# Where the raw expert weights lie, when they are loaded, and when the query copies may begin, in an eight-core attention and mixture-of-experts kernel

## The chip, the cores and the metric

The kernel is one program that runs on all eight cores of one Trainium2 chip. The time is device time in microseconds, of the slowest core. A core has TensorE (PE, with its weight loads as PEld), VectorE (DVE), ScalarE (ACT), GpSimd (POOL), and SyncE (SP), which here only issues transfers.

## The reference, cut to what matters

A batch of 32 sequences of 128 rows and width 128 goes through four blocks, each added to x. Every core has four sequences.

```
x = x + attention_A(layernorm(x), ctx)      # one head, only the top 32 scores of a row
x = x + ffn_B(layernorm(x))                 # 64 units, each a small 16-wide relu net
x = x + tanh(gate) * attention_C(layernorm(x), ctx)   # 16 heads of 64, softmax over 128 keys
x = x + moe_D(layernorm(x))                 # 8 experts of 128 -> 512 -> 128, top 2 gates

moe_D:  g = softmax(x @ Wg + bg), all but the two largest set to 0, divided by their sum
        h = gelu(x @ W1[e] + b1[e]);  y = sum over e of g[e] * (h @ W2[e] + b2[e])
```

## The kernel before, in words

All of a core's data stays on chip: x as 128 partitions by 4 sequences of 128 columns. Each engine has its own instruction list, written out by hand, and semaphores tie the lists together. There are four stages, A to D, one for each block.

**The experts' weights.** Stage D multiplies in fp16, so each fp32 expert matrix is turned into two fp16 ones, a high and a low part. POOL does this in `split_expert` (line 286): four `tensor_scalar` operations and two `tensor_tensor` operations for an expert, the first two in place on the raw weights. It increments the semaphore `e_split` at the end of an expert. POOL's list (lines 306 to 333) is: the bias of stage A added to x; expert 0; the bias of stage B added to x; experts 1 and 2; `boC`; a wait until the norm of stage C has written all of `xn`; expert 3; then the 16 softmax normalizations of stage C (line 330); then experts 4 to 7.

**Where the raw weights lie.** `raw` (line 105) puts the raw weights of experts 0 to 2 into `qT`, the tile that later holds the queries of stage C. Experts 3 to 7 lie in `w1raw` and `w2raw`. Since the queries overwrite that place, nobody may write `qT` before the splits of experts 0 to 2 are done. ACT waits for `e_split >= 3` in `copy_q` (line 800); DVE waits, ahead of its first query copy, for `e_split >= 4` (line 1106) and again for 3 (line 1107).

**The loads.** SP issues all transfers on one queue (lines 240 to 266). Six go out at once: x, wa, ctxT, cols, rows, wk. Then SP waits for the first two sequences' attention weights of stage A (`a_p`), issues expert 0 and wv, waits for the first update of x, issues expert 1, waits for the norm of stage B, issues expert 2 and wq, waits twice in stage B (`b_r`, `b_g`), and issues the rest around these waits. An expert is two transfers of 256 KB; wk, wv, wq and wo are 512 KB each.

**The start of stage C.** While stages A and B run, PE fills its gaps with the key and value projections (`fill`, 16 of them), which ACT copies out. Then, at lines 634 to 648, PE projects the queries of sequences 0 and 1 in eight chunks (line 470), two PSUM banks in turn, so chunk 2 must wait for the copy of chunk 0. DVE copies chunks 0, 1, 6 and 7 (`copy_q0`, line 1056), ACT chunks 2 to 5 (`copy_q`, line 802). The first scores (line 501) follow chunk 5. DVE takes their row maxima (`maxima`, line 1037), ACT the exponentials (line 810), DVE the reciprocals (line 1045), POOL the normalization, and PE transposes the result and multiplies it by the values.

**Stage D** starts on PE with `layer1(0)` (line 547), and the last operation ahead of the stores is a `combine` on DVE (line 1198). `layer1` waits for `e_split` of its expert.

Of the kernel before, what the change touches and what calls it, by code (L numbers as in the profile page):

```python
# [26 lines left out]
P = 128  # L27
B = 32
J = B // CORES
# [4 lines left out]
JP = J // 2  # L34
# [4 lines left out]
PE_H = INNER - DVE_H  # L39
UNITS = 2 * J  # L40
E, HID = 8, 512
# [37 lines left out]
def build(nc, t, out):  # L79
    with ExitStack() as ctx:  # L80
        def sb(name, shape, dt=F32):
            return ctx.enter_context(nc.sbuf_tensor(name, shape, dt))

        def sem(name):
            return ctx.enter_context(nc.semaphore(name))

        def blk(a, j, n=1):
            return a[:, P * j:P * (j + n)]
# [10 lines left out]
        wv = sb("wv_sb", [P, CH * P])  # L99
        wo = sb("wo_sb", [P, CH, P])  # L100
        qT = sb("qT", [P, CH, N])
        IN_QT = 3
        w1raw = sb("w1raw", [P, E - IN_QT, HID])
        w2raw = sb("w2raw", [P, E - IN_QT, HID])
        raw = [(qT[:, e, :], qT[:, e + IN_QT, :]) if e < IN_QT else (w1raw[:, e - IN_QT, :], w2raw[:, e - IN_QT, :])
               for e in range(E)]
        ident = blk(wa, A_ID)

        stats = sb("stats", [P, J, 6])
# [74 lines left out]
        def bank(b):  # L184
            return ps[:, b, :]

        def pair(a, p):
# [14 lines left out]
        ld_x, ld_ctx, ld_wa, ld_rows, ld_cols, ld_b2e, ld_wk, ld_wv, ld_wq, ld_wo = map(sem, (  # L202
            "ld_x", "ld_ctx", "ld_wa", "ld_rows", "ld_cols", "ld_b2e", "ld_wk", "ld_wv", "ld_wq", "ld_wo"))
        ld_e = [sem(f"ld_e{e}") for e in range(E)]
# [4 lines left out]
        var_ok, std_ok, xn_ok, turned, xT_ok = map(sem, ("var_ok", "std_ok", "xn_ok", "turned", "xT_ok"))  # L209
# [3 lines left out]
        a_max, a_neg, a_exp, a_p, a_t, a_tc, a_o, x_a = map(sem, ("a_max", "a_neg", "a_exp", "a_p", "a_t", "a_tc", "a_o", "x_a"))  # L213

        b_c1, b_diag, b_s, b_r, b_mac, b_g, b_o, bias_b, x_b = map(sem, (
            "b_c1", "b_diag", "b_s", "b_r", "b_mac", "b_g", "b_o", "bias_b", "x_b"))
# [5 lines left out]
        e_split, d_hi, d_lo, d_x32, d_lg, d_lgs, d_gap, d_tanh, d_gate, d_gt, d_gtc, d_b2, d_b2a = map(sem, (  # L222
            "e_split", "d_hi", "d_lo", "d_x32", "d_lg", "d_lgs", "d_gap", "d_tanh", "d_gate", "d_gt", "d_gtc", "d_b2",
            "d_b2a"))
# [3 lines left out]

            return blk(bank(L1[0] if s == STEPS - 1 and i else L2[s % 2]), i)

        E_A, E_B, E_C = 1, IN_QT, IN_QT + 1
        NF = CH + 2 * J
        NORM_D = 3

# [3 lines left out]
        @block.sync  # L238
        def _(sp):
            sp.dma_start(x[:, :], t["x"]).then_inc(ld_x, 16)  # L240
            sp.dma_start(wa[:, :], t["wa"]).then_inc(ld_wa, 16)
            sp.dma_start(ctxT[:, :], t["ctxT"]).then_inc(ld_ctx, 16)
            sp.dma_start(cols[:, :], t["cols"]).then_inc(ld_cols, 16)
            sp.dma_start(rows[:, :], t["rows"]).then_inc(ld_rows, 16)
            sp.dma_start(wk[:, :], t["wk"]).then_inc(ld_wk, 16)

            def load_expert(e):
                sp.dma_start(raw[e][0], t["w1"][e]).then_inc(ld_e[e], 16)
                sp.dma_start(raw[e][1], t["w2"][e]).then_inc(ld_e[e], 16)

            sp.wait_ge(a_p, JP)
            load_expert(0)
            sp.dma_start(wv[:, :], t["wv"]).then_inc(ld_wv, 16)
            sp.wait_ge(x_a, JP)
            load_expert(1)
            sp.wait_ge(xn_ok, 2 * J)
            load_expert(2)
            sp.dma_start(wq[:, :], t["wq"]).then_inc(ld_wq, 16)
            sp.wait_ge(b_r, PE_H // 2)
            load_expert(3)  # L260
            load_expert(4)
            sp.wait_ge(b_g, 1)
            for e in range(5, E):
                load_expert(e)
            sp.dma_start(wo[:, :, :], t["wo"]).then_inc(ld_wo, 16)
            sp.dma_start(b2e[:, :], t["b2e"]).then_inc(ld_b2e, 16)
            for j in range(J):

                sp.wait_ge(d_comb, JP * (E * (j // JP) + E - 1) + j % JP + 1)
                sp.dma_start(out[:, P * j:P * (j + 1)], blk(acc, j)).then_inc(stored, 16)  # L270
            sp.wait_ge(stored, 16 * J)


        @block.gpsimd
        def _(pool):
            own = Own(pool, pool_own)
            pool.memset(eps[:, 0:1], LN_EPS)
            pool.memset(eps[:, 1:2], LN_EPS * LN_EPS).then_inc(eps_ok, 1)
            pool.wait_ge(ld_wa, 16)
            pool.wait_ge(ld_cols, 16)  # L280
            pool.tensor_tensor(diag[:, :, :], ident.unsqueeze(1).to_broadcast([P, PE_H, P]),
                               cols[:, C_W2:C_W2 + PE_H].unsqueeze(2).to_broadcast([P, PE_H, P]),
                               ALU.mult).then_inc(b_diag, 1)


            def split_expert(e):
                w1, w2 = raw[e]
                pool.wait_ge(ld_e[e], 32)
                one = own.did(pool.tensor_scalar(w1, w1, float(W1SCALE), 0.0, ALU.mult, ALU.add))
                two = own.did(pool.tensor_scalar(w2, w2, float(W2SCALE), 0.0, ALU.mult, ALU.add))  # L290
                own.after(one)
                three = own.did(pool.tensor_scalar(w1hi[:, e, :], w1, 1.0, 0.0, ALU.mult, ALU.add))
                own.after(two)
                four = own.did(pool.tensor_scalar(w2hi[:, e, :], w2, 1.0, 0.0, ALU.mult, ALU.add))
                own.after(three)
                pool.tensor_tensor(w1lo[:, e, :], w1, w1hi[:, e, :], ALU.subtract)
                own.after(four)
                pool.tensor_tensor(w2lo[:, e, :], w2, w2hi[:, e, :], ALU.subtract).then_inc(e_split, 1)

            def add_bias(bias, normed, mark):  # L300

                pool.wait_ge(xn_ok, normed)
                xv = x[:, :].rearrange("p (j d) -> p j d", j=J)
                pool.tensor_tensor(xv, xv, bias.unsqueeze(1).to_broadcast([P, J, P]), ALU.add).then_inc(mark, 1)

            pool.wait_ge(ld_rows, 16)
            pool.wait_ge(a_wvo, 1)
            own.did(pool.tensor_tensor(boA[:, :], blk(wvo, 1), blk(rows, R_BO), ALU.add))
            own.after()
            add_bias(boA[:, :], J, bias_a)  # L310
            for e in range(E_A):
                split_expert(e)

            add_bias(blk(rows, R_BOUT), 2 * J, bias_b)
            for e in range(E_A, E_B):
                split_expert(e)
            pool.wait_ge(tg_ok, 1)
            own.did(pool.tensor_scalar(boC[:, :], blk(rows, R_BC), tgate[:, 0:1], 0.0, ALU.mult, ALU.add))

            pool.wait_ge(xn_ok, 3 * J)  # L320
            for e in range(E_B, E_C):
                split_expert(e)
            for u in range(2 * UNITS):
                if u == 4:
                    own.after()
                    add_bias(boC[:, :], 3 * J, bias_c)

                pool.wait_ge(c_rec, u + 1)
                pv = pr[:, u % 4, :].rearrange("p (a n) -> p a n", n=P)
                pool.tensor_tensor(pv, pv, prec[:, u % 4, :].unsqueeze(2).to_broadcast([P, 4, P]),  # L330
                                   ALU.mult).then_inc(c_norm, 1)
            for e in range(E_C, E):
                split_expert(e)
# [351 lines left out]
        def _(act):  # L685
# [109 lines left out]


            def copy_q(c):
                if c == 2:

                    act.wait_ge(e_split, IN_QT)  # L800
                act.wait_ge(q_mm, c + 1)
                act.activation(qT[:, c, 0:HALF], bank(FILL[c % 2])[:, 0:HALF], ACT.Copy, scale=-SCALE_C).then_inc(q_copy, 1)

# [23 lines left out]
            for c in range(2, CH - 2):  # L827
                copy_q(c)
                if c == 3:
                    copy_x_c(1)  # L830
# [50 lines left out]
        def _(dve):  # L881
# [116 lines left out]
            for k in range(DVE_H):  # L998
# [3 lines left out]
                w2 = cols[:, C_W2 + h:C_W2 + h + 1]  # L1002
# [51 lines left out]
            def copy_q0(c):  # L1054
                dve.wait_ge(q_mm, c + 1)
                dve.tensor_scalar(qT[:, c, 0:HALF], bank(FILL[c % 2])[:, 0:HALF], -SCALE_C, None, ALU.mult).then_inc(q_copy0, 1)  # L1056
# [46 lines left out]
                    next(steps, None)  # L1103


            dve.wait_ge(e_split, E // 2)
            dve.wait_ge(e_split, IN_QT)
            copy_q0(0)
            copy_q0(1)
            maxima(0)  # L1110
# [215 lines left out]
```

## Time and profile before

| | before |
|---|---|
| median of 3 runs | 149.12 us (148.98 to 160.44) |
| the profiled execution's own time | 149.53 us |
| its span, slowest core (core 6) | 147.8 us; the cores' spans are 144.4 to 147.8 |
| PE busy | 125.9 us, 85% |
| DVE busy | 104.4 us, 71% |
| ACT busy | 102.0 us, 69% |
| POOL busy | 65.8 us, 45% |
| moved by DMA | 8.07 MB, mean 55 GB/s |

The span runs from the first to the last instruction of a core; the time of the execution is a little longer. All times below are microseconds from the start of a core's span, unless marked ns. A PE duration is a model for its end, since matmuls are pipelined; starts are measured. The granted clock of PE is given as a share of 2.4 GHz: 1.00, or 0.50, which is 1.2 GHz.

### The profile page before, as it was taken

How to read it: one execution, taken by the hardware profiler on the slowest of the kernel's cores; microseconds unless marked ns; L12 is line 12 of the kernel's file. 1: busy time of each engine (PE TensorE's matmuls, PEld its weight loads, DVE VectorE, ACT ScalarE, POOL GpSimd, SP SyncE). 2: the span in 40 equal slices, each digit the busy share in tenths (PEclk: the TensorE clock that was granted, in tenths of full speed). 3: DMA queues.
4: the chain of work that ended last, by engine and by line, in shares of the span. 5: the costliest groups of instructions: out<-in, count | busy, mean ns of one | idle time of the engine just before them, and what ended most of it. 6: DMA issues, size and time to landing. Idle time of an engine off the chain costs nothing.

```text
span 147.8 us, 3217 instructions; the slowest of 8 cores (144.4 to 147.8 us)
## 1 busy us (share of the span) xinstructions
PE 125.9 (85%) x1136; PEld 97.1 (66%) x1136; DVE 104.4 (71%) x308; ACT 102.0 (69%) x290; POOL 65.8 (45%) x76
## 2 busy tenths in 40 slices
PE   0199989979942999999999779997949999999993
PEld 0067444456322668778878668986838899989993
DVE  0776995495722059955777998599999997776584
ACT  4147997594660548478877478899771898997960
POOL 0060419699365005763543348999998000000000
PEclk9999999999997589999999999999995999999999
DMA  4940295267992000000000000000000000100001
GB/s 107 238 150 0 42 232 154 59 232 209 234 328 82 0 0 0 0 7 0 7 2 0 0 4 0 0 4 0 0 0 4 2 0 4 36 4 2 0 4 36
DMA packets 4208, 8.07 MB, mean 55 GB/s; under 512 B 600, under 2 KB 1120, under 8 KB 4192
## 3 DMA queue, kind: packets, MB, share of 16 engines
q1 hardware_dynamic: 4192, 7.86, 18.9%
q8 instruction: 9, 0.15, 0.4%
q14 instruction: 7, 0.06, 0.1%
HBM read 7.60 MB, written 0.26 MB: 53 GB/s over the span
## 4 chain that ended last, share of the span: by engine, by line
PE 54%; DVE 18%; ACT 12%; issue 5%; DMA 4%; POOL 4%; SPq 1%; DVEq 0%
ACT pr L810 5%; PE ps L591 4%; PE ps L593 4%; PE ps L592 4%; DMA ctxT_sb<-ctxT 4%; PE ps L501 4%; PE ps L547 4%; PE ps L548 3%; PE ps L549 3%; PE ps L443 3%; PE ps L470 3%; PE ps L362 3%; PE ps L542 3%; DVE kT L1182 3%; PE ps L480 3%
## 5 line engine op out<-in xcount | busy, mean ns | idle before, releaser
L810 ACT ACTIVATE pr<-ps,nmax 128x128 f32<-128x128 f32 x64 | 22.7, 378 | 10.6 <-DVE nmax L1037 10.6
L330 POOL TENSOR_TENSOR pr<-pr,prec 128x512 f32<-128x512 f32 x16 | 16.7, 1042 | 26.0 <-DVE prec L1045 25.9
L859 ACT ACTIVATE kT<-ps,cols_sb 128x256 f32<-128x256 f32 x44 | 17.5, 475 | 5.8 <-PE ps L549 5.5
L591 PE MATMUL ps<-w2hi,kT 128*128 128x128 f16 x88 | 16.0, 224 | 3.1 <-DVE vA L1198 2.1
L547 PE MATMUL ps<-xhi,w1hi 128*128 128x256 f16 x64 | 17.9, 279 | 0.0
L548 PE MATMUL ps<-xlo,w1hi 128*128 128x256 f16 x64 | 17.9, 279 | 0.0
L549 PE MATMUL ps<-xhi,w1lo 128*128 128x256 f16 x64 | 17.7, 277 | 0.0
L593 PE MATMUL ps<-w2hi,kT 128*128 128x128 f16 x88 | 16.1, 225 | 0.0
L592 PE MATMUL ps<-w2lo,kT 128*128 128x128 f16 x88 | 16.1, 225 | 0.0
L1182 DVE TENSOR_TENSOR kT<-kT 128x1024 f16<-128x1024 f32 x10 | 12.7, 1269 | 4.0 <-ACT kT L873 3.9
L1037 DVE TENSOR_REDUCE nmax<-ps 128x4 f32<-128x512 f32 x16 | 10.6, 680 | 6.2 <-PE ps L501 6.2
L810 ACT ACTIVATION_READ_ACCUMULATOR pr<-ps,nmax 128x1 f32 x64 | 13.9, 216 | 0.0
L873 ACT ACTIVATE kT<-kT 128x1024 f16<-128x1024 f32 x11 | 11.6, 1054 | 0.9 <-ACT kT L859 0.4
L512 PE MATMUL ps<-wa_sb,pr 128*128 128x128 f32 x64 | 10.3, 283 | 2.3 <-POOL pr L330 2.3
L591 PEld LDWEIGHTS ps<-w2hi,kT 128*128 128x128 f16 x88 | 8.9, 101 | 4.2 <-ACT vC L873 2.3
L1052 DVE COPY pts<-ps 128x512 f32<-128x512 f32 x16 | 10.8, 678 | 0.4 <-PE ps L512 0.3
L470 PE MATMUL ps<-x,wq_sb 128*128 128x256 f32 x16 | 6.5, 548 | 4.6 <-DVE qT L1056 4.6
L501 PE MATMUL ps<-kT,qT 64*128 64x128 f32 x128 | 10.2, 304 | 0.0
L512 PEld LDWEIGHTS ps<-wa_sb,pr 128*128 128x128 f32 x64 | 6.9, 140 | 4.7 <-POOL pr L330 3.8
L501 PEld LDWEIGHTS ps<-kT,qT 64*128 64x128 f32 x128 | 8.6, 204 | 2.2 <-issue 2.2
L343 PE MATMUL ps<-wa_sb,xn 128*128 128x128 f32 x16 | 4.0, 329 | 6.4 <-DMA wa_sb<-wa 6.2
L1198 DVE SCALAR_TENSOR_TENSOR vA<-ps,gw,vA 128x128 f32<-128x128 f32 x28 | 8.5, 343 | 0.7 <-PE ps L593 0.7
(151 smaller groups left out, 347.4 us busy)
## 6 DMA issues: line engine op xcount, KB each, us to landing
qT<-w SPq DMA_DIRECT2D x6, 256.0 KB, 3.1
w1raw<-w SPq DMA_DIRECT2D x5, 256.0 KB, 4.7
w2raw<-w SPq DMA_DIRECT2D x5, 256.0 KB, 5.6
wk_sb<-wk SPq DMA_DIRECT2D x1, 512.0 KB, 7.4
wv_sb<-wv SPq DMA_DIRECT2D x1, 512.0 KB, 5.5
wq_sb<-wq SPq DMA_DIRECT2D x1, 512.0 KB, 4.4
wo_sb<-wo SPq DMA_DIRECT2D x1, 512.0 KB, 7.4
wa_sb<-wa SPq DMA_DIRECT2D x1, 384.0 KB, 4.9
```

The source lines that it names most:

```text
L330: pool.tensor_tensor(pv, pv, prec[:, u % 4, :].unsqueeze(2).to_broadcast([P, 4, P]), ALU.mult).then_inc(c_norm, 1)
L501: ins = pe.matmul(blk(bank(2 * (n % 2) + e), a), qT[r, 4 * g + a, P * j:P * (j + 1)], kT[r, 4 * g + a, P * j:P * (j + 1)], start=True, sto ...
L512: ins = pe.transpose(blk(bank(PT[u % 2]), a), blk(pr[:, u % 4, :], a), ident)
L547: pe.matmul(dst, wh, ah, start=True, stop=False)
L548: pe.matmul(dst, wh, al, start=False, stop=False)
L549: return pe.matmul(dst, wl, ah, start=False, stop=True)
L591: pe.matmul(result(s, i), hh, w2hi[:, e, w], start=(c == 0), stop=False)
L592: pe.matmul(result(s, i), hh, w2lo[:, e, w], start=False, stop=False)
L593: ins = pe.matmul(result(s, i), hl, w2hi[:, e, w], start=False, stop=(c == HC - 1))
L810: ins = act.activation(blk(pr[:, u % 4, :], a), blk(bank(u % 4), a), ACT.Exp, scale=-1.0, bias=nmax[:, u % 4, a:a + 1], accum_out=psums[:, ...
L859: act.activation(hid[s % 3][:, c, :], bank(L1[c])[:, 0:HALF], ACT.Gelu, scale=1.0 / W1SCALE, bias=cols[:, C_MB1 + k:C_MB1 + k + 1]).then_i ...
L1182: dve.tensor_tensor(hlo[s % 3], hid[s % 3], hhi[s % 3], ALU.subtract).then_inc(d_hlo, 1)
```

## The change

The raw weights of all eight experts get their own places in `w1raw` and `w2raw`; `qT` holds only queries. The waits of ACT and DVE for `e_split` ahead of the query copies go, the one for four experts among them. SP issues wv right behind wk, waits once (for `a_p`, as before), and then issues everything else with no further wait: experts 0 to 2, wq, experts 3 to 5, wo, experts 6 and 7, b2e. POOL's list and its order stay as they are.

```
-        IN_QT = 3
-        w1raw = sb("w1raw", [P, E - IN_QT, HID])
-        w2raw = sb("w2raw", [P, E - IN_QT, HID])
-        raw = [(qT[:, e, :], qT[:, e + IN_QT, :]) if e < IN_QT else (...)
-               for e in range(E)]
+        w1raw = sb("w1raw", [P, E, HID])
+        w2raw = sb("w2raw", [P, E, HID])
...
+            sp.dma_start(wv[:, :], t["wv"]).then_inc(ld_wv, 16)
             sp.wait_ge(a_p, JP)
             load_expert(0)
-            sp.dma_start(wv[:, :], t["wv"]).then_inc(ld_wv, 16)
-            sp.wait_ge(x_a, JP)
-            load_expert(1)
-            sp.wait_ge(xn_ok, 2 * J)
-            load_expert(2)
+            for e in range(1, 3):
+                load_expert(e)
             sp.dma_start(wq[:, :], t["wq"]).then_inc(ld_wq, 16)
-            sp.wait_ge(b_r, PE_H // 2)
-            load_expert(3)
-            load_expert(4)
-            sp.wait_ge(b_g, 1)
-            for e in range(5, E):
+            for e in range(3, 6):
                 load_expert(e)
             sp.dma_start(wo[:, :, :], t["wo"]).then_inc(ld_wo, 16)
+            for e in range(6, E):
+                load_expert(e)
...
             def copy_q(c):
-                if c == 2:
-                    act.wait_ge(e_split, IN_QT)
                 act.wait_ge(q_mm, c + 1)
...
-            dve.wait_ge(e_split, E // 2)
-            dve.wait_ge(e_split, IN_QT)
             copy_q0(0)
```

## Rows read from the trace of the kernel before

**Rows 1.** Cores: span in us and mean granted clock.
```profile
core 5: 146.9 us, clock 0.988
core 6: 147.8 us, clock 0.965
```
**Rows 2.** Waits of core 6: us in total, times, longest.
```profile
DVE qT L1056 <- POOL w2lo L298: 4.7, 1, 4.7
```
**Rows 3.** Timeline of POOL, core 6: start, duration, operation, [idle before it <-releaser].
```profile
21.54 0.62 POOL L289 TENSOR_SCALAR qT<-qT 128x512 f32<-128x512 f32 x1 [4.45 <-DMA qT<-w]
...
27.38 1.27 POOL L304 TENSOR_TENSOR x_res<-x_res,rows_sb 128x512 f32<-128x512 f32 x1 [1.23 <-DVE xn L911]
...
41.90 0.62 POOL L289 TENSOR_SCALAR w1raw<-w1raw 128x512 f32<-128x512 f32 x1 [3.74 <-DVE xn L911]
...
45.34 1.16 POOL L298 TENSOR_TENSOR w2lo<-w2raw,w2hi 128x512 f16<-128x512 f32 x1
56.22 2.13 POOL L330 TENSOR_TENSOR pr<-pr,prec 128x512 f32<-128x512 f32 x2 [9.72 <-DVE prec L1045]
```
**Rows 4.** Timeline of PE, DVE and ACT, core 6, around the queries.
```profile
40.75 1.43 PE L470 MATMUL ps<-x,wq_sb 128*128 128x256 f32 x4
...
41.22 0.60 DVE L911 TENSOR_SCALAR xn<-x_res,mv,rstd 128x128 f32<-128x128 f32 x2
...
42.02 0.38 PE L343 MATMUL ps<-wa_sb,xn 128*128 128x128 f32 x2
42.74 0.20 ACT L688 ACTIVATE scrap<-eps 128x1 f32<-128x1 f32 x1
...
47.01 3.83 PE L470 MATMUL ps<-x,wq_sb 128*128 128x256 f32 x8 [4.61 <-DVE qT L1056]
48.33 0.38 ACT L802 ACTIVATE qT<-ps 128x256 f32<-128x256 f32 x1 [5.38 <-PE ps L470]
...
52.88 0.69 DVE L1037 TENSOR_REDUCE nmax<-ps 128x4 f32<-128x512 f32 x1 [5.59 <-PE ps L501]
```
**Rows 5.** Stretches of core 6: length, PE busy (instructions), granted clock, DMA share, GB/s.
```profile
41.90:46.50 4.60, 0.50 (x4) 0.98 0.69 258
47.00:52.80 5.80, 5.79 (x25) 0.50 0.00 0
```
**Rows 6.** Timeline of core 0, the same place.
```profile
45.26 3.42 PE L470 MATMUL ps<-x,wq_sb 128*128 128x256 f32 x8 [4.61 <-DVE qT L1056]
...
49.80 0.69 DVE L1037 TENSOR_REDUCE nmax<-ps 128x4 f32<-128x512 f32 x1 [4.27 <-PE ps L501]
```
**Rows 7.** Core 5: its first queries (timeline), then by line: ns min/median/max, first to last start.
```profile
41.10 1.43 PE L470 MATMUL ps<-x,wq_sb 128*128 128x256 f32 x4
...
L1037 DVE TENSOR_REDUCE nmax<-ps x16: 659/679/692, 52.2 to 84.2; 128x4 f32<-128x512 f32 x16
L547 PE MATMUL ps<-xhi,w1hi x64: 269/273/273, 90.1 to 139.7; 128*128 128x256 f16 x64
L1198 DVE SCALAR_TENSOR_TENSOR vA<-ps,gw,vA x28: 336/343/351, 109.1 to 144.6; 128x128 f32<-128x128 f32 x28
```
**Rows 8.** The same of core 6.
```profile
L547 PE MATMUL ps<-xhi,w1hi x64: 269/273/421, 90.9 to 140.6; 128*128 128x256 f16 x64
L1198 DVE SCALAR_TENSOR_TENSOR vA<-ps,gw,vA x28: 332/343/351, 110.0 to 145.4; 128x128 f32<-128x128 f32 x28
```
**Rows 9.** Timeline of core 6: SP's issue of expert 0, first uses of earlier loads.
```profile
6.17 0.69 PE L343 MATMUL ps<-wa_sb,xn 128*128 128x128 f32 x2 [6.17 <-DMA wa_sb<-wa]
7.64 1.22 PE L370 MATMUL ps<-ctxT_sb,wa_sb 128*128 128x256 f32 x2 [0.78 <-DMA ctxT_sb<-ctxT]
...
16.60 0.33 SPq L248 DMA_DIRECT2D qT<-w  x1
```
**Rows 10.** Timeline of core 6: DVE beside POOL operations.
```profile
25.14 1.35 DVE L911 TENSOR_SCALAR xn<-x_res,mv,rstd 128x128 f32<-128x128 f32 x2
...
57.72 0.68 DVE L1060 TENSOR_SCALAR qT<-ps 128x512 f32<-128x512 f32 x1
```

More of the change, by code:

```diff
@@ L101, in build @@
         qT = sb("qT", [P, CH, N])
-        IN_QT = 3
-        w1raw = sb("w1raw", [P, E - IN_QT, HID])
-        w2raw = sb("w2raw", [P, E - IN_QT, HID])
-        raw = [(qT[:, e, :], qT[:, e + IN_QT, :]) if e < IN_QT else (w1raw[:, e - IN_QT, :], w2raw[:, e - IN_QT, :])
-               for e in range(E)]
+        w1raw = sb("w1raw", [P, E, HID])
+        w2raw = sb("w2raw", [P, E, HID])
         ident = blk(wa, A_ID)
@@ L229, in result @@
             return blk(bank(L1[0] if s == STEPS - 1 and i else L2[s % 2]), i)
-        E_A, E_B, E_C = 1, IN_QT, IN_QT + 1
+        E_A, E_B, E_C = 1, 3, 4
         NF = CH + 2 * J
@@ L247, in load_expert @@
             def load_expert(e):
-                sp.dma_start(raw[e][0], t["w1"][e]).then_inc(ld_e[e], 16)
-                sp.dma_start(raw[e][1], t["w2"][e]).then_inc(ld_e[e], 16)
+                sp.dma_start(w1raw[:, e, :], t["w1"][e]).then_inc(ld_e[e], 16)
+                sp.dma_start(w2raw[:, e, :], t["w2"][e]).then_inc(ld_e[e], 16)
+            sp.dma_start(wv[:, :], t["wv"]).then_inc(ld_wv, 16)
             sp.wait_ge(a_p, JP)
             load_expert(0)
-            sp.dma_start(wv[:, :], t["wv"]).then_inc(ld_wv, 16)
-            sp.wait_ge(x_a, JP)
-            load_expert(1)
-            sp.wait_ge(xn_ok, 2 * J)
-            load_expert(2)
-            sp.dma_start(wq[:, :], t["wq"]).then_inc(ld_wq, 16)
-            sp.wait_ge(b_r, PE_H // 2)
-            load_expert(3)
-            load_expert(4)
-            sp.wait_ge(b_g, 1)
-            for e in range(5, E):
+            for e in range(1, 3):
+                load_expert(e)
+            sp.dma_start(wq[:, :], t["wq"]).then_inc(ld_wq, 16)
+            for e in range(3, 6):
                 load_expert(e)
             sp.dma_start(wo[:, :, :], t["wo"]).then_inc(ld_wo, 16)
+            for e in range(6, E):
+                load_expert(e)
             sp.dma_start(b2e[:, :], t["b2e"]).then_inc(ld_b2e, 16)
@@ L286, in split_expert @@
             def split_expert(e):
-                w1, w2 = raw[e]
+                w1, w2 = w1raw[:, e, :], w2raw[:, e, :]
                 pool.wait_ge(ld_e[e], 32)
```

## The prediction

> **What bounds the kernel now.** I first read the spans of the cores: the slowest is core 6, and core 5 is 0.9 us behind it [rows 1]. They differ in the clock, and that will matter. In the list of waits the long one of POOL is off the path, and the row to see is [rows 2]: DVE waits 4.7 us for a split operation of POOL before its first query copy. PE then waits 4.61 us for that copy, and ACT 5.38 for PE [rows 4]. So all three engines stand still at once, which no other wait of the list shows.
>
> The timelines say why. POOL is through with expert 2 by 41.90 - 3.74 = 38.16 [rows 3], but may begin expert 3 only when `xn` is written, at 41.90, and ends it at 45.34 + 1.16 = 46.50. DVE's wait asks for four experts, so it includes this one. PE has done query chunks 0 and 1 from 40.75 and turned `xn` at 42.02 [rows 4]; chunk 2 starts at 47.01. The stall costs a second time: in 41.90 to 46.50 PE is busy for 0.50 us, and behind it, in 47.00 to 52.80, its granted clock is 0.50, that is 1.2 GHz, while it is busy for 5.79 of 5.80 us [rows 5].
>
> **What follows is carried rigidly.** From the first maxima to the first `layer1` it takes 90.1 - 52.2 = 37.9 us on core 5 [rows 7] and 90.9 - 52.9 = 38.0 on core 6 [rows 4, 8]. From there to the last combine it is 144.6 - 90.1 = 54.5 on core 5 [rows 7] and 145.4 - 90.9 = 54.5 on core 6 [rows 8]. Core 6 has some matmuls of 421 ns in that last part, so it met the low clock again there, where core 5's longest took 273; the length is the same all the same. So what the first maxima gain, the end gains. The stage C loop starts from them, and POOL's late splits (experts 4 to 7) stand behind the sixteenth normalization, so they move with it.
>
> **Part 1: the waits ahead of the query copies go.** I lay the new start of stage C out for core 6, all terms from [rows 4]:
> - DVE ends `xn` at 41.22 + 0.60 = 41.82 and now copies chunk 0 at once. ACT's copy of this shape takes 0.38, DVE's of twice the columns 0.68 [rows 10]; with 0.45, nearer to the first, it ends at 42.27.
> - PE ends the turn of `xn` at 42.02 + 0.38 = 42.40; that now comes later than the copy, so chunk 2 starts at 42.40 rather than 47.01. That is 4.6 us.
> - ACT's table load for the exponential ends with 42.74 + 0.20 = 42.94. At half clock ACT's first copy came 48.33 - 47.01 = 1.32 behind the start of chunk 2; at full clock half of that, 0.66, gives 43.06. The table load just stays hidden; it would cost if PE were any faster.
> - From chunk 2 to the first maxima: 52.88 - 47.01 = 5.87 at half clock. Halved in whole it is 2.94, the lower bound. The upper bound without a fall of the clock is core 0, whose clock rose earlier: 49.80 - 45.26 = 4.54 [rows 6]. Part of it is copies by ACT, which do not scale: PE's part is four chunks and sixteen score matmuls, ACT's the two copies of 0.38 and one of x between chunks 3 and 4. I lay them in a row: first result 0.66, two copies 0.38 each until chunk 5 may start (1.42), chunk 5 some 0.5, scores some 1.1, together 3.0, with 0.3 for what a semaphore costs between them: 3.3. It is near the lower bound, as it should be, since the half-clock stretch was all PE.
>
> The first maxima come at 42.40 + 3.3 = 45.7, so 7.2 us earlier than 52.88; bounds 45.3 to 46.9. From the first query it is 45.7 - 40.75 = 4.95. Core 5 has its first maxima at 52.2 [rows 7]. Its first query starts at 41.10, so by the same 4.95 its new first maxima come at 46.05, a gain of 6.15; it had less of the low clock to lose (11.1 from first query to first maxima, core 6 12.1).
>
> **Part 2: wv first, the rest in one burst.** SP issues wv as the seventh transfer. On this queue transfers land in the order of issue: wa is there at 6.17, ctxT at 7.64 [rows 9]. So wv delays none of those, and I cost it at nothing; if it took their bandwidth, every core would start later by what it takes from ctxT, at most some 1 us. Expert 0 is issued at 16.60 as before and used at 21.54 [rows 3, 9], now without wv beside it: nothing, since POOL then waits 1.23 for `xn` in any case. Then 4.7 MB more stand in the queue (14 expert transfers of 256 KB, wq, wo). Expert 0 took 21.54 - 16.60 = 4.94 us for 0.52 MB; if each further 0.52 MB took as long, expert 1 would be there at 26.5 (needed 27.38 + 1.27 = 28.65, behind the bias), expert 2 at 31.4 (a split of 4.6 later, 33.2), wq at 36.4 (40.75), expert 3 at 41.3 (41.90) [rows 3, 4]. Even at this slow pace nothing is late, and the queue has moved 258 GB/s [rows 5], over twice as much. SP has nothing else to do until the stores, so a longer issue there holds nobody up. Cost nothing; gain nothing either, since no load is waited for later than expert 0.
>
> **Part 3: DVE and POOL now overlap.** Expert 3's split (41.90 to 46.50) had DVE idle beside it. Now the copies and first maxima run there. Rows show both outcomes: `xn` of stage B took 1.35 for two operations at 25.14, while POOL ended expert 0's split (it ran to 27.38 - 1.23 = 26.15), against 0.60 [rows 3, 4, 10]; the query copy at 57.72 took 0.68 beside POOL's normalizations of 56.22 to 58.35 [rows 3, 10]. The copies read PSUM, as that one does, so I take nothing. The upper bound is one POOL operation of 0.62 ahead of each of two copies and of 1.16 ahead of another, 2.4 us. The Trainium skill (SBUF — State Buffer, § Who interferes with whom) says that DVE and GpSimd share one pair of SBUF ports, held as an exclusive lock for a whole instruction, and this speaks against the change wherever a query copy takes that pair; by it alone the sum would be up to those 2.4 us worse, while the row at 57.72 says that copies out of PSUM stay out of it. In the other direction, POOL being slowed: expert 3 ends at 46.50, the first normalization was at 56.22, 3.3 behind the first maxima, so now at 49.0. That cover is 2.5 us.
>
> **Sum.** Core 6: 7.2, plus 0.1 for the start of the loop at full clock (38.0 against 37.9), 147.8 - 7.3 = 140.5. Core 5: 146.9 - 6.15 = 140.75, now the slowest. The execution took 149.53 for a span of 147.8; so 140.75 + 1.75 = 142.5. Its own time is 0.4 above the median of the runs shown, which gives 142.1; I forecast 142.3. Changes under 2%, about 3 us, are what a measurement here can hardly tell from none.
>
> **Rivals.**
> - **The clock falls all the same**, or DVE is locked out as in part 3. The start of stage C then takes 5.87 from chunk 2, first maxima at 48.3, and the gain on core 5 is some 3.5 to 4: about 144.8. For: there are still short gaps between chunks. Against: PE's idle 4.6 us, the only such gap ahead of the fall, is gone. With the lock the same figure comes out. 0.17.
> - **A new wait takes the place** of the old one: POOL late for the first normalization, or the loop bound by something I read as following. Past the 2.5 us of cover each us of POOL counts in full; a gain of 1 to 3: 146 to 148. Against it stand the equal lengths of [rows 7, 8]. 0.08.
> - **Slower: expert 0 lands with the burst.** If the queue shared its bandwidth among all it holds, expert 0 would come last instead of first. 5.2 MB at the 258 GB/s of [rows 5] would put it at 36.9. From its landing POOL has some 20 us of work until the first normalization (a split 4.6, the bias 1.27, three more splits 13.8, and `boC`), due at 49.0. A landing behind 36.2 eats the whole gain; at 40 that is 11 us late, and the kernel takes some 153. Against it is the order in which the first six landed [rows 9]. 0.05.
> - **More than forecast**: the loads out of the way and halves all round, under 141: 0.05.
> - My forecast, 141 to 143.8: 0.65.
>
> Faster by over 2% means under 146.1: forecast, first rival and the gain beyond it, 0.87. Within: 0.08. Slower: 0.05. The range takes in the bounds of part 1 (45.3 to 46.9) and the first rival: 140.8 to 145.2.
>
> **What would show it.** On core 5 or 6: no wait of DVE on POOL's split; the first copy some 1.1 behind the first query; first maxima 5.0 behind it; clock 1.00 from 40 to 50; expert 3's split of 4.6 to 5.5 in length beside it; 37.9 and 54.5 unchanged. POOL's first wait for a load should end no later than 21.5. A first maxima more than 6.5 behind the first query refutes part 1, a clock of 0.50 there its second half; a POOL wait for an expert's load behind 25 refutes part 2.

## The result, and the profile after

The changed kernel takes 142.43 us (median of 4 runs, 141.98 to 142.76) against 149.44 of before on the same chip, a ratio of 0.954 with a 95% interval of 0.949 to 0.959. The forecast was 142.3. Run once more, beside other experiments, it took 142.12, ratio 0.954 (0.951 to 0.958). In some runs of any of these kernels the time is some per cent longer, mostly with a lower clock on one die, and the ratios leave those runs out.

The spans of the cores, with the slowest of now:

```profile
core 6: 138.3 us, clock 0.988
core 7: 140.9 us, clock 1.000
```

It was 147.8 for core 6 and 146.9 for core 5 [rows 1]; the sum had 140.75 for the slowest. Which core is slowest changes from run to run: in this profile it is the one whose first query starts last. Core 7 has it at 41.30, where core 6 of before had it at 40.75 [rows 4].

The start of stage C on core 7, from the timeline (start, duration, engine, line, operation, idle before it and its releaser); line 336 is 343 of before, 463 is 470, 1046 is 1056, 1027 is 1037, 282 is 289, 291 is 298, 323 is 330:

```profile
41.30 1.43 PE L463 MATMUL ps<-x,wq_sb 128*128 128x256 f32 x4
...
42.29 0.91 DVE L1046 TENSOR_SCALAR qT<-ps 128x256 f32<-128x256 f32 x2
...
42.57 0.38 PE L336 MATMUL ps<-wa_sb,xn 128*128 128x128 f32 x2
...
42.79 2.33 PE L463 MATMUL ps<-x,wq_sb 128*128 128x256 f32 x8
...
43.29 0.20 ACT L681 ACTIVATE scrap<-eps 128x1 f32<-128x1 f32 x1
43.49 0.88 ACT L792 ACTIVATE qT<-ps 128x256 f32<-128x256 f32 x2
...
46.24 0.69 DVE L1027 TENSOR_REDUCE nmax<-ps 128x4 f32<-128x512 f32 x1 [3.05 <-PE ps L494]
```

From the first query to the first copy it is 0.99, to chunk 2 1.49, to the first maxima 4.94, and this last length is 4.94 or 4.95 on all eight cores. Before, from the first query to the first maxima, it was 12.1 on core 6 and 11.1 on core 5 [rows 4, 7]. The four chunks that took 3.83 at half clock take 2.33. The same stretches by window (length, busy time and instructions of PE, PEld, DVE, ACT and POOL, granted clock, DMA share, GB/s):

```profile
42.40:47.10 4.70, 4.70 (x32) 3.08 (x30) 1.58 (x4) 3.10 (x8) 4.60 (x6) 1.00 0.00 0
47.10:52.00 4.90, 4.72 (x34) 3.64 (x34) 4.23 (x10) 4.38 (x25) 2.08 (x2) 1.00 0.00 0
```

Beside [rows 5] this shows both halves of the gain: PE busy 4.70 of 4.70 where it was 0.50 of 4.60, and a clock of 1.00 behind it where it was 0.50. The DMA columns are 0 there now, for the loads are through by 39 (the 40 slices of the profile's page read 184, 267, 281, 296, 349 and 122 GB/s from 17.6 to 38.7, then 0).

POOL, core 7:

```profile
22.09 0.62 POOL L282 TENSOR_SCALAR w1raw<-w1raw 128x512 f32<-128x512 f32 x1 [4.32 <-DMA w2raw<-w]
...
27.93 1.26 POOL L297 TENSOR_TENSOR x_res<-x_res,rows_sb 128x512 f32<-128x512 f32 x1 [1.24 <-DVE xn L901]
...
42.45 0.62 POOL L282 TENSOR_SCALAR w1raw<-w1raw 128x512 f32<-128x512 f32 x1 [3.77 <-DVE xn L901]
...
45.90 1.16 POOL L291 TENSOR_TENSOR w2lo<-w2raw,w2hi 128x512 f16<-128x512 f32 x1
49.44 2.12 POOL L323 TENSOR_TENSOR pr<-pr,prec 128x512 f32<-128x512 f32 x2 [2.38 <-DVE prec L1035]
```

Only expert 0 is waited for, as before. The split of expert 3 takes 4.61 beside the copies, and POOL's idle time ahead of the first normalization has shrunk from 9.72 [rows 3] to 2.38. The rest, by line, answers to [rows 7, 8]:

```profile
L1027 DVE TENSOR_REDUCE nmax<-ps x16: 661/680/692, 46.2 to 78.3; 128x4 f32<-128x512 f32 x16
L540 PE MATMUL ps<-xhi,w1hi x64: 269/273/273, 84.1 to 133.8; 128*128 128x256 f16 x64
L1186 DVE SCALAR_TENSOR_TENSOR vA<-ps,gw,vA x28: 334/342/352, 103.1 to 138.6; 128x128 f32<-128x128 f32 x28
```

84.1 - 46.2 = 37.9, and 138.6 - 84.1 = 54.5: nothing of the gain was given back.

### The profile page after: what moved, and what is told of

Read it like the earlier page. It is cut to its first block, busy times and chain, and to the rows that moved or that the text cites. A ratio compares the mean times of both kernels' runs of the same rounds, so it can differ in the third digit from the quotient of the medians.

```text
span 140.9 us, 3215 instructions; the slowest of 8 cores (138.0 to 140.9 us)
## 1 busy us (share of the span) xinstructions
PE 122.0 (87%) x1136; PEld 94.4 (67%) x1136; DVE 104.2 (74%) x308; ACT 101.7 (72%) x290; POOL 65.7 (47%) x76
## 4 chain that ended last, share of the span: by engine, by line
PE 59%; DVE 19%; ACT 9%; issue 5%; DMA 4%; POOL 1%; SPq 1%; DVEq 0%
PE ps L355 5%; ACT pr L800 5%; DMA ctxT_sb<-ctxT 4%; PE ps L584 4%; PE ps L586 4%; PE ps L585 4%; PE ps L352 4%; DVE kT L1170 4%; PE ps L436 3%; PE ps L540 3%; PE ps L494 3%; PE ps L541 3%; PE ps L542 3%; PE ps L535 3%; PE ps L473 3%
## 5 line engine op out<-in xcount | busy, mean ns | idle before, releaser
L584 PE MATMUL ps<-w2hi,kT 128*128 128x128 f16 x88 | 15.3, 219 | 3.1 <-DVE vA L1186 2.1
L540 PE MATMUL ps<-xhi,w1hi 128*128 128x256 f16 x64 | 17.4, 272 | 0.0
L541 PE MATMUL ps<-xlo,w1hi 128*128 128x256 f16 x64 | 17.4, 272 | 0.0
L586 PE MATMUL ps<-w2hi,kT 128*128 128x128 f16 x88 | 15.3, 219 | 0.0
L585 PE MATMUL ps<-w2lo,kT 128*128 128x128 f16 x88 | 15.3, 219 | 0.0
L291 POOL TENSOR_TENSOR w2lo<-w2raw,w2hi 128x512 f16<-128x512 f32 x8 | 10.3, 1289 | 0.0
L289 POOL TENSOR_TENSOR w1lo<-w1raw,w1hi 128x512 f16<-128x512 f32 x8 | 10.2, 1279 | 0.0
L336 PEld LDWEIGHTS ps<-wa_sb,xn 128*128 128x128 f32 x16 | 2.4, 159 | 11.3 <-DMA wa_sb<-wa 6.7
L282 POOL TENSOR_SCALAR w1raw<-w1raw 128x512 f32<-128x512 f32 x8 | 6.0, 751 | 8.1 <-DMA w2raw<-w 4.3
```

The costliest lines, as they stand in the source:

```text
L540: pe.matmul(dst, wh, ah, start=True, stop=False)
L541: pe.matmul(dst, wh, al, start=False, stop=False)
L584: pe.matmul(result(s, i), hh, w2hi[:, e, w], start=(c == 0), stop=False)
L585: pe.matmul(result(s, i), hh, w2lo[:, e, w], start=False, stop=False)
L586: ins = pe.matmul(result(s, i), hl, w2hi[:, e, w], start=False, stop=(c == HC - 1))
```

## The experiments

**one_wait: the kernel before, one line less.**

```
-            dve.wait_ge(e_split, E // 2)
             dve.wait_ge(e_split, IN_QT)
```

> The kernel before with one line less: DVE's wait for four split experts goes; its wait for three stays, the raw weights of experts 0 to 2 stay in qT, and all loads stay where they were. Theory (the wait on expert 3 is the whole change): expert 2 is split by 38.2, so the copies start as in the changed kernel; about 142.5, the same as the changed kernel. Rival (the own buffers or the earlier loads carry part): between 144 and 148.

142.31, ratio 0.955 (0.948 to 0.962). The raw weights still lie in qT and the loads still wait, and the whole gain is there. The wait that the shared buffer needs (three experts) was over by 38.2 in the kernel before [rows 3] and cost nothing; the wait for the fourth expert was the cost.

**old_loads: the changed kernel with SP's order of before.**

```
-            sp.dma_start(wv[:, :], t["wv"]).then_inc(ld_wv, 16)
             sp.wait_ge(a_p, JP)
             load_expert(0)
+            sp.dma_start(wv[:, :], t["wv"]).then_inc(ld_wv, 16)
+            sp.wait_ge(x_a, JP)
...
```

> The changed kernel with SP's order and waits of the kernel before (wv behind expert 0, four waits between the loads); buffers and copies as changed. Theory: the burst gives and costs nothing, 142.4 within 0.7. Rival (the burst takes bandwidth or delays code loading): faster by over 1 us. Rival (the burst helps by taking transfers out of the query phase): slower by over 1 us.

142.46, ratio 0.957 (0.951 to 0.963), against 142.43 and 142.12 for the changed kernel. The burst gives nothing and costs nothing that these runs could show.

**wait_back: the changed kernel with the wait for four experts.**

```
+            dve.wait_ge(e_split, E // 2)
             copy_q0(0)
```

> The changed kernel with DVE's wait for four split experts put back ahead of its first query copy. Theory: all of the gain goes, 149.4 within 1; a wait of 4.7 us of DVE on POOL and a clock of 0.50 from 47 to 51 or 54. Rival (other parts carry some of the gain): 144 to 148.

148.75, from a single run that counts, so there is no ratio. Its trace is that of before again. Waits of its core 6 (us in total, times, longest), and as windows the stretch from the split's end to the first maxima and the stall ahead of it:

```profile
DVE qT L1046 <- POOL w2lo L291: 4.7, 1, 4.7
PE ps L463 <- DVE qT L1046: 4.6, 1, 4.6
```

```profile
46.80:52.20 5.40, 4.91 (x25) 3.28 (x25) 0.76 (x2) 1.99 (x5) 0.00 (x0) 0.60 0.00 0
42.00:46.80 4.80, 0.69 (x4) 0.35 (x3) 0.10 (x1) 1.22 (x2) 4.59 (x6) 0.74 0.00 0
```

In the stall PE is busy for 0.69 us and the DMA share is 0.00, where it was 0.69 before [rows 5]. The clock falls all the same, so the loads beside the stall had no part in it. In this run the other parts of the change carry nothing that this wait doesn't take back.

**warm_stall: the stall kept, PE kept busy in it.** It prices the clock alone.

```
             turn_x(2, 1, bank(TURN[1]))
+            for _ in range(10):
+                pe.matmul(bank(ACCB)[:, 0:HALF], blk(wq, 0), pair(x32, 0), start=True, stop=True)
             queries(range(2, CH - 2))
```

> The kernel before, its stall kept, with ten more 128x256 fp32 matmuls on PE behind the turn of xn, into a PSUM bank that nobody reads (some 4.4 us of PE's work where it stood idle 4.6). Theory (the stall costs a second time by the clock): granted clock 1.00 from 40 to 55, first maxima 3.4 to 3.9 behind the end of expert 3's split instead of 5.0 to 6.4, wait of 4.7 us of DVE unchanged, and 147.0 to 148.0. Rival (the clock is not set by PE's idle time there): clock 0.50 as before, 149.4 or a little more.

147.65, ratio 0.990 (0.981 to 0.999). Core 3, first query to the end of the split, and from there to the first maxima:

```profile
41.30:47.10 5.80, 5.76 (x27) 4.57 (x26) 0.77 (x3) 2.20 (x4) 4.60 (x6) 1.00 0.75 275
47.10:51.10 4.00, 3.61 (x26) 2.42 (x26) 0.77 (x3) 1.94 (x5) 0.00 (x0) 1.00 0.00 0
```

DVE still waits 4.7 for POOL, and the clock stays at 1.00 there, on all eight cores. The first maxima come 4.0 behind the split's end, against 52.88 - 46.50 = 6.4 on core 6 of before [rows 3, 4] (I had expected 3.4 to 3.9). So the fall of the clock came from PE's idle time, and of the way from 149.1 to 142.3 it holds some 1.5 (0.2 to 2.8 by the interval), the stall itself the other 5.3. The traces give both parts with less noise. With the stall and the full clock, the first maxima come 9.75 us behind the first query on all eight cores; without the stall it is 4.94, so the stall alone is 4.8. The clock's part, from 4.0 up to what the cores of before took behind the split's end, is 1.1 (core 0) to 2.4 (cores 1, 6 and 7); on core 5, which started late and was nearly the slowest, it was 1.3. The kernel's time follows the slowest core, so it shows less than the 2.4.

**expert0_last, twice: the slow rival, given a price.**

```
             sp.wait_ge(a_p, JP)
-            load_expert(0)
             for e in range(1, 3):
...
                 load_expert(e)
+            load_expert(0)
             sp.dma_start(b2e[:, :], t["b2e"]).then_inc(ld_b2e, 16)
```

> The changed kernel with expert 0's two transfers issued last of the burst instead of first. It puts a price on the slow rival. Theory (transfers of a queue land in the order of issue; POOL has some 20 us of work from expert 0 to the first normalization): expert 0 lands near 37 to 38, the first normalization comes near 57.5 instead of 49.4, and the kernel takes 149 to 152. Rival (the queue shares its bandwidth among what it holds): expert 0 lands not much later than now, under 30, and the time is 142.4 within 1.

> The kernel with expert 0 issued last, once more, for a second profile. Theory: 151 to 152, 19.8 us from POOL's first split operation to its first normalization without a gap. Rival: the first profile's order (no gap on POOL) does not repeat.

153.41, ratio 1.023 (1.014 to 1.032), and 152.56, ratio 1.026 (1.015 to 1.036): slower than the kernel before, and whether by more than 2% stays open. Both medians lie above what I had expected (149 to 152, then 151 to 152). POOL of core 2 in the second:

```profile
38.01 0.62 POOL L282 TENSOR_SCALAR w1raw<-w1raw 128x512 f32<-128x512 f32 x1 [21.11 <-DMA w2raw<-w]
...
56.71 1.15 POOL L291 TENSOR_TENSOR w2lo<-w2raw,w2hi 128x512 f16<-128x512 f32 x1
58.89 2.13 POOL L323 TENSOR_TENSOR pr<-pr,prec 128x512 f32<-128x512 f32 x2 [1.02 <-DVE prec L1035]
```

POOL waits 21.11 us for expert 0 here. Issued first of the burst, expert 0 is used at 22.09 (core 7 of the changed kernel); issued last, at 38.01, some 16 us later. A queue that shared its bandwidth among all it holds would have brought it near the end of the burst (36.9 by the prediction) in both kernels, so that rival is out. POOL's work from there is 56.71 + 1.15 - 38.01 = 19.9 us, where the prediction counted some 20. The expectation put the first normalization at 57.5 with POOL as its bound; here it is 58.9, and POOL idles 1.02 ahead of it. DVE's update of x had waited 8.8 us for the late bias of stage B and PE 7.39 us for the norm behind it, and the clock was back at 0.50 for the queries, which the expectations had left out:

```profile
41.00:45.00 4.00, 0.00 (x0) 0.72 0.00 0
45.00:49.00 4.00, 2.07 (x4) 0.50 0.00 0
49.00:53.00 4.00, 4.00 (x11) 0.50 0.00 0
```

On core 7 of the same run POOL went from 36.34 to 56.16 without a gap. "No gap" thus held on that core and not on this one: on the eight cores POOL idles between 0 and 1.21 us ahead of the first normalization, so the two chains end almost together.

**pool_more: how much cover POOL has left.**

```
                 split_expert(e)
+            for k in range(4):
+                own.did(pool.tensor_tensor(w2lo[:, E_C + k, :], w2raw[:, E_B, :], w2hi[:, E_B, :], ALU.subtract))
```

> The changed kernel with four more tensor_tensor operations on POOL behind expert 3's split, 1.12 us apart, 4.5 us in all, on data that the later splits overwrite. Theory (POOL's idle 2.4 us ahead of the first normalization is its cover, and each us past it counts in full): first normalization 2.1 later, end 2.1 later, about 144.5. Rival (the loop catches up): under 143.3. Rival (no cover): 146.9.

144.08, ratio 0.970 (0.964 to 0.975), 2.0 above the changed kernel beside it. Core 0:

```profile
45.85 4.50 POOL L317 TENSOR_TENSOR w2lo<-w2raw,w2hi 128x512 f16<-128x512 f32 x4
50.30 2.04 POOL L325 TENSOR_TENSOR pr<-pr,prec 128x512 f32<-128x512 f32 x2
```

From the first maxima to the first `layer1` it now takes 39.9 to 40.0 us instead of 37.9, on all cores. So of 4.5 us of more work 2.4 were free and the rest counted in full. That is the cover of part 3.

**no_xn_wait: expert 3's split beside DVE's normalization.** Only this line goes:

```
-            pool.wait_ge(xn_ok, 3 * J)
             for e in range(E_B, E_C):
                 split_expert(e)
```

> The changed kernel without POOL's wait for xn ahead of expert 3's split, so that the split runs some 3.8 us earlier, beside DVE's statistics and normalization of stage C. Theory (a DVE tensor_scalar from SBUF to SBUF waits for a POOL operation, as at 25.14 before the change): xn is written 0.5 to 1.5 us later and the kernel is slower by as much, 143 to 144. Rival (the ports do not matter there): 142.4, POOL's idle time ahead of the first normalization grows from 2.4 to 6.

146.81, ratio 0.986 (0.980 to 0.992): 4.7 us above the changed kernel, three times the most that I had expected. From its core 4, DVE's pair that writes `xn`, POOL's first and last operation of the split, and PE's turn behind it; then the durations of all sixteen normalizing operations, ns min/median/max:

```profile
38.23 0.62 POOL L282 TENSOR_SCALAR w1raw<-w1raw 128x512 f32<-128x512 f32 x1
...
39.07 4.08 DVE L900 TENSOR_SCALAR xn<-x_res,mv,rstd 128x128 f32<-128x128 f32 x2
...
41.67 1.15 POOL L291 TENSOR_TENSOR w2lo<-w2raw,w2hi 128x512 f16<-128x512 f32 x1
42.95 0.59 PE L335 MATMUL ps<-wa_sb,xn 128*128 128x128 f32 x2 [3.22 <-DVE xn L900]
```

```profile
L900 DVE TENSOR_SCALAR xn<-x_res,mv,rstd x16: 319/343/3828, 5.4 to 112.5; 128x128 f32<-128x128 f32 x16
```

One operation took 3.83 us where the median is 0.34. It did not wait for one operation of POOL but for all of them, until 42.82; on every one of the eight cores one such operation took 3.6 to 3.8. Behind PE's idle 3.22 the low clock came back: core 4 takes 6.31 from its first query to its first maxima, not 4.94. Seven cores lost time this way; core 0, idle for 3.00, takes 5.06.

**no_xn_wait_gaps: the same, each operation of that one split waiting for the end of the one before.**

```
+                if gaps:
+                    own.after()
                 two = own.did(pool.tensor_scalar(w2, w2, float(W2SCALE), 0.0, ALU.mult, ALU.add))
-                own.after(one)
+                own.after(two if gaps else one)
...
```

> The kernel without POOL's wait for xn, and in expert 3's split alone each operation waits for the end of the one before. In the kernel without the gaps DVE's second normalization of a pair took until POOL's last split operation ended, 4.1 us for a pair that takes 0.60. Theory (DVE gets no turn as long as POOL's operations come back to back, and gets one in a gap): the pair takes under 1.8 us and the time is 142.5 to 144. Rival (the gaps change nothing, DVE waits until POOL has no work at all): 146.8 or more.

143.93, ratio 0.967 (0.960 to 0.975). POOL's operations now start 0.7 to 0.8 apart and DVE gets its turn in the gaps (core 0):

```profile
38.18 0.62 POOL L283 TENSOR_SCALAR w1raw<-w1raw 128x512 f32<-128x512 f32 x1
38.89 0.62 POOL L286 TENSOR_SCALAR w2raw<-w2raw 128x512 f32<-128x512 f32 x1
39.15 0.69 DVE L903 TENSOR_SCALAR xn<-x_res,mv,rstd 128x128 f32<-128x128 f32 x2
...
41.42 2.15 DVE L903 TENSOR_SCALAR xn<-x_res,mv,rstd 128x128 f32<-128x128 f32 x2
```

The first pair takes 0.69, the second, against the long `tensor_tensor` pair, 2.15 (I had expected under 1.8). So for this operation the price is set by the gaps: without one, it waits for the whole train; with them, for one operation at a time.

**spread_4: a version faster than both the kernel before and the changed one.** Expert 4's six operations move from behind the sixteenth normalization into POOL's idle time between normalizations 5 and 11 (`split_steps` is `split_expert` as a generator, one operation a step).

```
+            cur = {e: split_steps(e) for e in range(E_C, 5)}
+            spread = {4: (4,), 5: (4, 4), 6: (4,), 7: (4,), 9: (4,)}
             for u in range(2 * UNITS):
...
+                for e in spread.get(u, ()):
+                    next(cur[e])
-            for e in range(E_C, E):
+            for e in range(5, E):
```

> The changed kernel with expert 4's six split operations placed one or two at a time behind the softmax normalizations 5 to 8 and 10 of stage C, where POOL stands idle 0.8 to 1.3 us between two of them, instead of behind the sixteenth. Theory (stage D's DVE is held up by POOL's splits, and a split fewer there frees it earlier): stage C unchanged at 37.9, stage D 0.5 to 1.5 shorter than 55.2, about 141.2. Rival (stage D is bound elsewhere): 142.1. Rival (the normalizations come late behind the inserted operations): slower, up to 144.

139.12, ratio 0.936 (0.929 to 0.944). On core 2, the slowest:

```profile
L1051 DVE TENSOR_REDUCE nmax<-ps x16: 661/680/692, 45.3 to 77.3; 128x4 f32<-128x512 f32 x16
L564 PE MATMUL ps<-xhi,w1hi x64: 269/273/273, 83.2 to 129.8; 128*128 128x256 f16 x64
L1210 DVE SCALAR_TENSOR_TENSOR vA<-ps,gw,vA x28: 340/344/351, 101.0 to 134.6; 128x128 f32<-128x128 f32 x28
```

Stage C is 37.9 as before, stage D 134.6 - 83.2 = 51.4 instead of 54.5: 3.1 us, twice the most that I had expected. (The expectation's 55.2 for stage D is 54.5 in these rows.) The reason is in DVE's small operations of the fourth norm, that of stage D. First the changed kernel (core 7), while POOL still splits; then this one (core 2), behind POOL's last split operation at 98.32 + 1.17:

```profile
99.36 1.08 DVE L1081 TENSOR_TENSOR newt<-newt 128x2 f32<-128x2 f32 x1
...
100.40 1.66 POOL L282 TENSOR_SCALAR w1raw<-w1raw 128x512 f32<-128x512 f32 x1
101.50 0.56 DVE L1084 SCALAR_TENSOR_TENSOR newt<-newt,var 128x2 f32<-128x2 f32 x1
102.02 0.61 POOL L283 TENSOR_SCALAR w2raw<-w2raw 128x512 f32<-128x512 f32 x1
...
107.34 0.16 DVE L1087 SCALAR_TENSOR_TENSOR rstd<-newt 128x2 f32<-128x2 f32 x1
```

```profile
98.42 1.08 DVE L1105 TENSOR_TENSOR newt<-newt 128x2 f32<-128x2 f32 x1
...
100.56 0.15 DVE L1108 SCALAR_TENSOR_TENSOR newt<-newt,var 128x2 f32<-128x2 f32 x1
...
103.34 0.16 DVE L1111 SCALAR_TENSOR_TENSOR rstd<-newt 128x2 f32<-128x2 f32 x1
```

Up to the first of these lines both kernels take 15.2 us from their first `layer1` (99.36 - 84.14 and 98.42 - 83.20). From there to the last it is 8.0 against 4.9, which is the whole gain of 3.1, and from the last to the last combine it is 31.3 in both. Five operations of two columns lie in that stretch which take 0.55 to 1.11 us in the changed kernel and 0.15 to 0.16 here. They do not wait for POOL's whole train: the one at 101.50 ends at 102.06, with the POOL operation that was running (100.40 + 1.66), though POOL's next one follows without a gap.

**spread_45: expert 5's as well.**

```
+            spread = {4: (4,), 5: (4, 4), 6: (4,), 7: (4,), 8: (5,), 9: (4,), 10: (5,), 11: (5, 5), 12: (5,), 13: (5,)}
```

> As the kernel with expert 4 spread, and expert 5's six operations behind normalizations 9 and 11 to 14 as well. Theory: a further gain of up to 1 in stage D, about 140.5. Rival (they meet DVE's small operations of the fourth norm in stage C and hold them up): stage C longer than 37.9 by 0.5 to 2, 142 to 143.5.

140.92, ratio 0.945 (0.937 to 0.953), slower than with one. Its core 1 has stage C at 87.2 - 45.6 = 41.6 and stage D at 136.8 - 87.2 = 49.6:

```profile
L1051 DVE TENSOR_REDUCE nmax<-ps x16: 659/681/692, 45.6 to 78.6; 128x4 f32<-128x512 f32 x16
L564 PE MATMUL ps<-xhi,w1hi x64: 269/273/273, 87.2 to 132.0; 128*128 128x256 f16 x64
L1210 DVE SCALAR_TENSOR_TENSOR vA<-ps,gw,vA x28: 340/344/352, 101.6 to 136.8; 128x128 f32<-128x128 f32 x28
```

Stage D gains 1.8 more; stage C loses 3.7, the rival's sign and more than its size. There POOL's added operations meet the small operations of the fourth norm, which DVE starts while stage C still runs: line 1108, 0.16 elsewhere, takes 1.12 at 79.16, and line 1105 takes 1.08 at 75.80. And behind a stretch in which PE stood half idle the clock fell (stretch, length, PE busy, granted clock, DMA share, GB/s):

```profile
76.00:78.00 2.00, 0.92 (x12) 1.00 0.00 0
78.00:85.00 7.00, 5.86 (x34) 0.51 0.01 2
```

Four of the eight cores had such a fall in stage C; the other four did not, though PE stood idle there in the same way (core 0, 74.93 to 76.93: busy for 0.92 of 2.00 too, clock 1.00 there and in the 7 us behind). What decides between them no run here shows. Core 2, without a fall, has 83.7 - 43.9 = 39.8 for stage C, and so have the other three and core 3, whose fall was short; the remaining three have 41.5 to 41.7. So about half of core 1's loss is the held-up operations, and half is the clock. Without the fall the two stages take 39.8 + 49.9 = 89.7, against 37.9 + 51.4 = 89.3 with one expert spread: most of the 1.8 us that this kernel loses comes with the clock.

## Why the prediction was right, point by point

- **The bound.** The one wait on [rows 2] was the whole change: taking it away alone gave 0.955, putting it back took the trace back. Shown.
- **Part 1, the sum.** 4.95 from first query to first maxima was forecast, 4.94 came. That it came so close is in part luck, for two terms were off and cancelled. Chunk 2 started 1.49 behind the first query, not 1.65: I had it start where the turn of `xn` ends, but that end is modelled (42.57 + 0.38 = 42.95 on core 7), and chunk 2 started at 42.79. From chunk 2 to the first maxima it was 46.24 - 42.79 = 3.45, not 3.3. ACT's table load, which I had as hidden with 0.12 to spare, now ends last: ACT's first copy starts at 43.49, where the operation behind the load ends (43.29 + 0.20). That is 2.19 behind the first query, not 2.31.
- **The clock.** That the half-speed stretch was the stall's second cost was argued from its place; the run that kept the stall and filled it shows it.
- **Part 2, the loads.** Costed at nothing, and old_loads and the changed kernel agree within 0.4. The sign I had named, POOL's first wait ending no later than 21.5, was set badly: it ended at 22.09 because core 7 began late. From the issue at 17.25 it is 4.84, against 4.94 before.
- **Part 3, DVE beside POOL.** The copies kept their price (two in 0.91, the split 4.61), as the row at 57.72 said, and the cover of 2.5 measured 2.4. But the upper bound that I gave with it was wrong in kind: I counted one POOL operation ahead of a DVE one, which is what the two-column operations of stage D show (0.55 to 1.11 us), while the 128x128 normalization waited for every POOL operation that followed without a gap, 3.83 us. The Trainium skill (SBUF — State Buffer, § Who interferes with whom) says that the one that issues first has the pair for its whole instruction and the other fully blocks; the traces agree for the two-column operations, and for the 128x128 one they show the block over a train of instructions, not over one. It did not matter here since no such operation stood in that stretch.
- **The rivals.** The clock did not fall in stage C (1.00 on core 7 throughout). No new wait came but that for ACT's table load. The slow one was real in its price: by the prediction a landing behind 36.2 eats the whole gain, and landings of 36.3 to 38.0 made the kernel slower than before.
- **The sum over the cores.** 140.75 for the slowest span, 140.9 measured. The 37.9 and 54.5 behind the first maxima held on every core. The 140.75 was for core 5 with its first query at 41.10, the 140.9 is core 7 with it at 41.30; how late the latest core begins was taken over from the profile of before, and that it was nearly the same again is luck.

## What to carry to other kernels

When all engines stand still at one place, look at what the semaphore counts, and not only at why there is a wait: a count one too high here turned a free guard into 6.8 us. A stall of TensorE of that length cost again behind it, at half clock, so count both. Before filling an idle GpSimd, look at what VectorE does beside it. Here copies out of PSUM kept their price, a 128x128 normalization from SBUF to SBUF waited for the whole train, and two-column operations waited for one GpSimd operation each, which adds up in a chain of them. Moving one expert's six operations gained 3.0 us, while moving the next one's lost 1.8.

## What the runs showed of the hardware that I had not expected

- A DVE `tensor_scalar` from SBUF to SBUF of 0.34 us took 3.83 beside five POOL operations without gaps, on core 4 of no_xn_wait, and 3.6 to 3.8 on the others; with gaps of some 0.1 us between them a pair of them took 0.69 to 2.15.
- Many DVE operations on two columns took 0.55 to 1.12 us beside POOL's splits, where they take 0.15 to 0.16 without them, and each ended with the POOL operation that was running: they got their turn between two POOL operations without a gap, which the 128x128 `tensor_scalar` did not. Why the two differ no run here shows. 4.6 us of POOL's work moved away from such a chain gave 3.1 us of stage D.
- The other way round, a POOL operation of 0.62 us took 1.66 where a DVE `tensor_tensor` of 128x1024 had started just before it (100.37 and 100.40 on core 7 of the changed kernel).
- A second fall of the clock, in stage D, cost nothing: cores with it and cores without it took 54.5 us for that stage [rows 7, 8].
